# Wide attention: the softmax sums of a pair of heads gathered into one 128x128 square, inverted there, and spread back over 512 columns

**Trace summary.** The page is one execution under the profiler, slowest core; times in us unless marked ns, Lnnn a source line. Parts: engine busy times, 40 slices in busy tenths (PEclk is TensorE's granted clock), DMA queues, the critical chain, the costliest instruction groups (busy, mean ns, idle before and its releaser), DMA issues. The chain is left out here.

```text
span 2348.4 us, 42316 instructions
## 1 busy us (share of the span) xinstructions
PE 1978.3 (84%) x12666; PEld 995.4 (42%) x12666; DVE 1700.1 (72%) x3962; ACT 1051.8 (45%) x1981; POOL 642.6 (27%) x1132
## 2 busy tenths in 40 slices
PE   4688878868688898989898989859999999979996
PEld 2344444436434444444453534322333333237774
DVE  5577767757657777777868787677888888835666
ACT  1455545545244343434334333306666666644432
POOL 0122222225335554555445554500000000000000
PEclk8899999989799999999999999869999999999998
DMA  4300000000122222212222222100000000000000
GB/s 87 79 11 11 11 11 11 11 1 1 25 68 61 52 69 54 61 47 67 54 54 63 58 54 58 25 9 11 11 11 10 10 10 9 1 1 5 9 9 14
DMA packets 91745, 71.85 MB, mean 31 GB/s; under 512 B 22240, under 2 KB 89440, under 8 KB 91616
## 3 DMA queue, kind: packets, MB, share of 16 engines
q1 hardware_dynamic: 91616, 70.25, 12.2%
HBM read 8.60 MB, written 2.10 MB: 5 GB/s over the span
## 5 line engine op out<-in xcount | busy, mean ns | idle before, releaser
L498 ACT ACTIVATE last_probs<-banks 128x512 f32<-128x512 f32 x512 | 282.3, 595 | 158.2 <-PE banks L661 156.1
L1612 ACT ACTIVATE wide_probs<-banks 128x512 f32<-128x512 f32 (+1 forms) x384 | 200.9, 525 | 331.6 <-PE banks L1733 327.9
L372 DVE TENSOR_REDUCE last_neg_max<-banks 128x2 f32<-128x1024 f32 x256 | 309.2, 1221 | 51.8 <-PE banks L567 47.7
L1438 DVE TENSOR_REDUCE wide_neg_max<-banks 128x1 f32<-128x128 f32 (+3 forms) x512 | 229.2, 469 | 65.5 <-PE banks L1634 63.8
L498 ACT ACTIVATE first_probs<-banks 128x512 f32<-128x512 f32 (+1 forms) x384 | 190.3, 523 | 192.5 <-PE banks L661 191.7
L372 DVE TENSOR_REDUCE first_neg_max<-banks 128x2 f32<-128x256 f32 (+3 forms) x256 | 204.0, 821 | 80.7 <-PE banks L571 78.7
L1453 DVE RECIPROCAL wide_inverse<-banks 128x128 f32<-128x128 f32 x256 | 241.2, 945 | 9.7 <-PE banks L1657 9.4
L1733 PE MATMUL banks<-wide_q,wide_k 128*128 128x512 bf16 (+3 forms) x1024 | 204.9, 303 | 4.9 <-DMA wide_q<-wide_max_t 3.3
L661 PE MATMUL banks<-last_q_alone,last_qkt 128*128 128x512 bf16 x512 | 174.6, 386 | 15.3 <-ACT last_probs L498 7.5
L1646 PE MATMUL banks<-wide_probs,wide_v 128*64 128x512 f32 (+3 forms) x1024 | 180.8, 453 | 3.1 <-POOL wide_probs L1413 3.1
L567 PE MATMUL banks<-last_qkt,last_q_alone 128*128 128x512 bf16 x512 | 158.9, 393 | 16.1 <-DVE last_neg_max L372 9.9
(11 more groups left out here) (276 smaller groups left out, 3590.7 us busy)
## 6 DMA issues: line engine op xcount, KB each, us to landing
wide_q<-wide_part_high SPq DMA_DIRECT2D x128, 128.0 KB, 2.4
wide_k<-wide_part_high SPq DMA_DIRECT2D x256, 64.0 KB, 2.0
wide_q<-wide_part_low SPq DMA_DIRECT2D x128, 64.0 KB, 2.0
wide_k<-wide_part_low SPq DMA_DIRECT2D x128, 64.0 KB, 2.0
first_q_alone<-first_qkt SPq DMA_DIRECT2D x28, 128.0 KB, 2.5
last_q_alone<-last_qkt SPq DMA_DIRECT2D x28, 128.0 KB, 2.6
first_q_alone<-first_max_t SPq DMA_DIRECT2D x128, 2.0 KB
wide_q<-wide_max_t SPq DMA_DIRECT2D x128, 2.0 KB
```

The source lines that it names most:

```text
L372: nc.vector.tensor_reduce(s.neg_max[:, g, c, 2 * half:2 * half + 2], PS[:, bank:bank + 2, 0:keys], AX.X, ALU.max, negate=True).then_inc(s. ...
L498: nc.scalar.activation(s.probs[:, n % KEPT * GH + j, 0:width], PS[:, ST + j % 2, 0:width], ACT.Exp, scale=scale).then_inc(s.exp_done.sem, 1)
L1438: nc.vector.tensor_reduce(s.neg_max[:, p, c, a:a + 1], PS[:, n % 2, 0:P * (c + 1)], AX.X, ALU.max, negate=True).then_inc(s.row_max.sem, 1)
L1612: nc.scalar.activation(s.probs[:, sub, 0:width], PS[:, ST + i % 2, 0:width], ACT.Exp, scale=scale).then_inc(s.exp_done.sem, 1)
```

**Timings so far.**

| | before |
|---|---|
| time, median of three | 2354.6 us |
| profiled execution, its own time | 2350.18 us |
| its span, first to last instruction | 2348.4 us |
| PE matmul busy | 1978.3 us (84%) |
| DVE busy | 1700.1 us (72%) |
| ACT busy | 1051.8 us (45%) |
| POOL busy | 642.6 us (27%) |
| mean granted TensorE clock | 0.954 of full speed |

**Task.**

```python
def _L1_attn_ref(x, Wq, Wk, Wv, Wo, gamma, beta):
    q = jnp.einsum('bsd,hde->bhse', x, Wq)
    k = jnp.einsum('bsd,hde->bhse', x, Wk)
    v = jnp.einsum('bsd,hde->bhse', x, Wv)
    scores = jnp.einsum('bhse,bhte->bhst', q, k)
    scores = jnp.where(causal, scores / jnp.sqrt(jnp.float32(E)), -jnp.inf)
    attn = jax.nn.softmax(scores, axis=-1)
    out = jnp.einsum('bhst,bhte->bhse', attn, v)
    y = x + out.transpose(0, 2, 1, 3).reshape(B, S, H * E) @ Wo
    ... # layer norm of y with gamma, beta
```

**Change tried.** The two products with ones over 512 columns become eight products over 128 columns. Their weights are `head_rows`, in which head a has ones in every second of 32 columns; the product for columns c*128 to c*128+127 is set on partitions 32c to 32c+31 of the first 128 columns of bank 6, so that one 128x128 square holds all 1024 sums (each repeated 16 times). DVE inverts that square in one instruction, in sub 3. In sub 5 PE spreads it with four products, whose weights `spread_rows` pick for each 128 columns the two rows of the heads and repeat each on 64 partitions. ACT copies the 512 columns from bank 6 to `inverse`. The multiplication stays in sub 1. The selectors are made once, on POOL, before the first turn.

```diff
--- before.py
+++ after.py
@@ -1228,6 +1228,9 @@
         self.max_t = sb("max_t", [4, PAIRS, SEQ], BF16)
         self.probs = sb("probs", [P, nu * 2, SEQ])
         self.sums = sb("sums", [P, 2, 2, SEQ])
+        self.head_rows = sb("head_rows", [P, 2, QUAD])
+        self.spread_rows = sb("spread_rows", [P, TILES, P])
+        self.compact = sb("compact", [P, P])
         self.inverse = sb("inverse", [P, SEQ])
         self.y, self.y_norm = sb("y", [P, TILES, D]), sb("y_norm", [P, TILES, D])
         self.cleared, self.ready = sig("cleared"), sig("ready")
@@ -1245,7 +1248,9 @@
         self.scores, self.exp_done = sig("scores", PAIRS * nu * 2), sig("exp_done", PAIRS * nu * 2)
         self.added, self.sums_done = sig("added", PAIRS * 4), sig("sums_done", PAIRS)
         self.masked, self.pv_done = sig("masked", PAIRS * nu), sig("pv_done", PAIRS * nu)
-        self.inverted, self.out_t_ready = sig("inverted", PAIRS * TILES), sig("out_t_ready", PAIRS)
+        self.selectors_ready = sig("selectors_ready")
+        self.inverted, self.spread_done = sig("inverted", PAIRS), sig("spread_done", PAIRS)
+        self.inverse_kept, self.out_t_ready = sig("inverse_kept", PAIRS), sig("out_t_ready", PAIRS)
 
     NORMS = {(1, 5): "y_norm1", (2, 2): "y_scale", (2, 4): "y_norm2", (3, 0): "y_add", (3, 2): "norm", (3, 5): "xn"}
     AFTER = ["wo", "y_norm1", "y_scale", "y_norm2", "y_add"]
@@ -1308,6 +1313,7 @@
     scale = float(HD64) ** -0.5
 
     ST, OUT, SUMS, STAGE = 2, 4, 6, 7
+    SPREAD = 5
     FILLS = PAIRS * TILES * 2
     out_t = core.X1[:, :, :].rearrange("p (a c) d -> p a (c d)", a=PAIRS)
 
@@ -1425,7 +1431,20 @@
                 s.norm1.power(nc, pool, BATCH - 1)
                 s.norm2.power(nc, pool, BATCH - 1)
 
-            one_by_one(pool, lambda: s.norm.power(nc, pool, 0), turn, after)
+            def before():
+                s.norm.power(nc, pool, 0)
+                nc.gpsimd.memset(s.head_rows[:, :, :], 0.0)
+                nc.gpsimd.memset(s.spread_rows[:, :, :], 0.0).then_inc(s.selectors_ready.sem, 1)
+                pool.wait_ge(s.selectors_ready.sem, 1)
+                for a in range(2):
+                    nc.gpsimd.memset(s.head_rows[:, a, a::2], 1.0)
+                for c in range(TILES):
+                    rows = s.spread_rows[:, c, :].rearrange("p (a e) -> p a e", a=2)
+                    last = nc.gpsimd.affine_select(out=rows, in_=rows, compare_op=ALU.not_equal, fill=1.0,
+                                                   base=-QUAD * c, pattern=[[-1, 2], [0, HD64]], channel_multiplier=1)
+                last.then_inc(s.selectors_ready.sem, 1)
+
+            one_by_one(pool, before, turn, after)
 
         @block.vector
         def _(dve):
@@ -1443,29 +1462,26 @@
                     nc.vector.tensor_tensor(s.max_parts[:, p, :, :, 1], s.neg_max[:, p, :, :],
                                             s.max_parts[:, p, :, :, 0], ALU.subtract).then_inc(s.max_ready.sem, 1)
 
-            def invert(t, p, c):
-
-                first = isinstance(t, int) and t * PAIRS + p == 0
-                if c == 0:
-                    dve.wait_ge(s.sums_done.sem, s.sums_done.at(t, p + 1))
-                    if not first:
-                        dve.wait_ge(s.out_t_ready.sem, s.out_t_ready.at(t, p))
-                nc.vector.reciprocal(s.inverse[:, c * P:(c + 1) * P], PS[:, SUMS, c * P:(c + 1) * P]).then_inc(
-                    s.inverted.sem, 1)
+            def invert(t, p):
+
+                dve.wait_ge(s.sums_done.sem, s.sums_done.at(t, p + 1))
+                if not (isinstance(t, int) and t * PAIRS + p == 0):
+                    dve.wait_ge(s.spread_done.sem, s.spread_done.at(t, p))
+                nc.vector.reciprocal(s.compact[:, :], PS[:, SUMS, 0:P]).then_inc(s.inverted.sem, 1)
 
             def keep_products(t, p):
 
-                dve.wait_ge(s.inverted.sem, s.inverted.at(t, TILES * (p + 1)))
+                dve.wait_ge(s.inverse_kept.sem, s.inverse_kept.at(t, p + 1))
                 nc.vector.tensor_tensor(out_t[:, p, :], PS[:, OUT + p % 2, :], s.inverse[:, :], ALU.mult).then_inc(
                     s.out_t_ready.sem, 1)
 
             def finish_pair(pair, sub, t, kind):
 
-                back, c = {3: (1, 0), 4: (1, 1), 5: (1, 2), 0: (2, 3), 1: (2, TILES)}.get(sub, (0, 0))
+                back = {3: 1, 1: 2}.get(sub, 0)
                 if back and (pair >= back or kind != "first"):
                     t_of, p = (t, pair - back) if pair >= back else (t - 1, pair - back + PAIRS)
-                    if c < TILES:
-                        invert(t_of, p, c)
+                    if back == 1:
+                        invert(t_of, p)
                     else:
                         keep_products(t_of, p)
 
@@ -1544,10 +1560,8 @@
 
             def after():
                 chain = Chain(dve, s.link, counted[0])
-                invert(BATCH - 1, PAIRS - 2, TILES - 1)
                 keep_products(BATCH - 1, PAIRS - 2)
-                for c in range(TILES):
-                    invert(BATCH - 1, PAIRS - 1, c)
+                invert(BATCH - 1, PAIRS - 1)
                 keep_products(BATCH - 1, PAIRS - 1)
                 for name in s.AFTER:
                     step(chain, s.stage("after", BATCH), name, BATCH - 1, 0)
@@ -1599,6 +1613,13 @@
                 nc.scalar.activation(s.max_t[:, 0, :], PB[0:4, OUT, 0:SEQ], ACT.Copy).then_inc(s.first_max_kept.sem, 1)
                 keep_first_v(2)
 
+            def keep_inverse(t, p):
+
+                act.wait_ge(s.spread_done.sem, s.spread_done.at(t, p + 1))
+                if not (isinstance(t, int) and t * PAIRS + p == 0):
+                    act.wait_ge(s.out_t_ready.sem, s.out_t_ready.at(t, p))
+                nc.scalar.activation(s.inverse[:, :], PS[:, SUMS, :], ACT.Copy).then_inc(s.inverse_kept.sem, 1)
+
             def turn(t, kind):
                 stage = s.stage(kind, t)
                 for pair in range(PAIRS):
@@ -1613,13 +1634,16 @@
                                              scale=scale).then_inc(s.exp_done.sem, 1)
                         for name, ahead, p in s.beside(pair, sub, kind):
                             step(stage, name, t + ahead, p)
-
-            one_by_one(act, before, turn, lambda: None)
+                        if sub == SPREAD and (pair or kind != "first"):
+                            keep_inverse(t if pair else t - 1, (pair - 1) % PAIRS)
+
+            one_by_one(act, before, turn, lambda: keep_inverse(BATCH - 1, PAIRS - 1))
 
         @block.tensor
         def _(pe):
             pe.wait_ge(core.constants_ready.sem, core.constants_ready.per_turn)
             pe.wait_ge(core.weights_c.sem, core.weights_c.per_turn)
+            pe.wait_ge(s.selectors_ready.sem, 2)
 
             def row_scores(t, n, first):
 
@@ -1652,11 +1676,20 @@
 
                 pe.wait_ge(s.added.sem, s.added.at(t, 4 * (p + 1)))
                 if not (isinstance(t, int) and t == 0 and p == 0):
-                    pe.wait_ge(s.inverted.sem, s.inverted.at(t, TILES * p))
+                    pe.wait_ge(s.inverse_kept.sem, s.inverse_kept.at(t, p))
                 for a in range(2):
-                    last = nc.tensor.matmul(PS[HD64 * a:HD64 * (a + 1), SUMS, :], core.ones[:, 0:HD64],
-                                            s.sums[:, p % 2, a, :], start=True, stop=True)
+                    for c in range(TILES):
+                        last = nc.tensor.matmul(PS[QUAD * c:QUAD * (c + 1), SUMS, 0:P], s.head_rows[:, a, :],
+                                                s.sums[:, p % 2, a, c * P:(c + 1) * P], start=a == 0, stop=a == 1)
                 last.then_inc(s.sums_done.sem, 1)
+
+            def spread_inverse(t, p):
+
+                pe.wait_ge(s.inverted.sem, s.inverted.at(t, p + 1))
+                for c in range(TILES):
+                    last = nc.tensor.matmul(PS[:, SUMS, c * P:(c + 1) * P], s.spread_rows[:, c, :], s.compact[:, :],
+                                            start=True, stop=True)
+                last.then_inc(s.spread_done.sem, 1)
 
             def values(p, bank):
 
@@ -1748,10 +1781,13 @@
                                 products(t - 1, PAIRS * nu - 1)
                         if sub == 2 and (pair or kind != "first"):
                             sum_rows(t if pair else t - 1, (pair - 1) % PAIRS)
+                        if sub == SPREAD and (pair or kind != "first"):
+                            spread_inverse(t if pair else t - 1, (pair - 1) % PAIRS)
 
             def after():
                 products(BATCH - 1, PAIRS * nu - 1)
                 sum_rows(BATCH - 1, PAIRS - 1)
+                spread_inverse(BATCH - 1, PAIRS - 1)
                 step(s.stage("after", BATCH), "wo", BATCH - 1, 0)
 
             one_by_one(pe, before, turn, after)
```

**Predicted.** PE was taken to bound the wide attention, busy 88.9 us of 100. Per pair 0.93 + 0.1 - 0.66 = 0.37 us, over 64 pairs +24 us; the forecast was 2376 us, slower, range 2336 to 2416 us.

**Outcome.** New time over old: 1.0113, so slower.

The changed kernel takes 2384.14 us (median of four, 2378.78 to 2390.84) against 2356.23 us, a ratio of 1.0113 with a 95% interval of 1.0087 to 1.0138: slower by some 28 us. In the profiled executions the time lies in the changed block: from the first sum product of the wide attention to that of its last pair went 839.0 us before and 869.7 us after.

A forecast was written before the change was run, and what follows sets the result against it.

The forecast's parts named there:

- the spread and its wait: PE, sub 5: eight instructions of 0.116 us, 0.93 us a pair, plus about 0.1 us of waiting before the next scores.
- the relief of DVE: Three of four reciprocals removed: PE idles 29 us less behind DVE in 44 pairs, 0.66 us per pair.
- the rest: Gathering much as the old sums, 1.08 us; ACT's copy, 0.6 us, has room; making selectors and the shorter tail cancel.
- gathering: On PE: 16 short instructions on narrow weights, 0.9 us plus latency, much as the old sums' 1.08 us, more likely dearer.
- all 18.0 us before the plain scores: PE's idle time behind DVE before the plain scores, 18.0 us in 44 pairs, should go.
- 11 of the 49.1 us before the k products: PE's idle time before k products: mostly a fixed chain no reciprocal lengthens; 11 us of 49.1 counted as going.
- ACT's copy: The extra copy on ACT, estimated at 0.6 us a pair, falls on an engine with room.
- strongest way to the other side: Nearly all 67 us of PE waits per 44 pairs goes, 1.4 us per pair: near 2331 us; faster given 0.28.

**Why the prediction was right, and where its terms were not.**

The forecast was 2376 us, slower, within 2336 to 2416 us; measured were 2384.1 us against 2356.2 before. The direction and its reason were right: PE, which had no room, got more work than DVE's relief was worth to it. That the size came out too is in good part luck. The sum was +66 us for the spread and its wait, -42 us for the relief of DVE, nothing for the rest: +24, or 2378.6 us, of which the forecast kept a little clear. In the block that changed, from its first sum product to its last, the traces show another sum: relief -7 us, gathering -4 us, spread and copy +31 us, a reload of PE's loop +11 us, together 839.0 to 869.7 us (one trace each, so good to a microsecond or two). Relief and spread were each put some 35 us too large, and the two errors cancel.

- **The main cause: four spreading products a pair on the engine that has no room.** Without them and the copy behind them the kernel took 2340.9 us instead of 2384.1. They were put at 0.93 us plus 0.1 us of wait. That price was right: they hold back the next scores by 0.99 us, and done twice they lengthened a quiet pair (one with neither norm nor output projection beside it) by 0.89 us and the kernel by some 50 us. What the first spread adds is less, some 0.5 us a pair with the reload taken off. Before the change PE took 1.16 us there for products that take 1.02, so 0.14 us had been a wait already; and without the spread PE only waits for something else, 21.3 us in all for the transfer that brings the row maxima.
- **The gathering was taken to cost what the old sums did; it is cheaper.** The next scores start 0.58 us after it instead of 1.01. Sixteen instructions of 128 columns in 0.58 us is at most 0.036 us each, less than the 0.057 us of the narrow transposes from which the estimate came, so they seem to have overlapped. The Trainium skill ("TensorE: Matmul & The Clock Gate", Part 3: Packing small matmuls) says that products whose outputs lie on different groups of 32 partitions run side by side in the array; the 0.036 us agree, but no kernel here put the groups on the same partitions. Half of the gathering left out gave only 0.02 us a pair, most likely because an exponential holds the scores behind it. The 0.43 us show in the pair only where PE is its pace: with the spread left out a quiet pair stayed at 12.04 us, and in the block the gathering was worth 4.4 us.
- **The relief of DVE was put at 0.66 us a pair, 42 us in all; this step failed.** Three of four reciprocals taken out of the kernel before, with nothing else changed, left it at 2356.4 us against 2356.8, and shortened the block by 7.1 us, which idle times in the next block took back. The step counted PE's waits for DVE as if the reciprocals made them: all 18.0 us before the plain scores and 11 of the 49.1 us before the k products. With the reciprocals gone these waits fell by 6.4 us in the whole block, from 84.9 to 78.5. A quiet pair stayed at 12.04 us, and PE stood 0.87 us before its k products as before: that wait runs from PE's own q product through the ACT copy to the low part, and no reciprocal stood in it. In the changed kernel the k wait did fall by 11.9 us, near the 11 counted, but the wait for row maxima, which was to go, stayed (19.4 for 18.0 us). The one place of a turn that gained by the relief alone is the pair behind the output projection, where DVE has the norm of y to do: PE's waits for row maxima fell there from 2.74 to 1.21 us and the pair from 15.19 to 13.65 us. At the loop's end 1.0 to 1.4 us a turn went again: DVE stood idle there, while packets came through an instruction queue that is empty in the kernel before. What brings them is open.
- **Not in the sum at all: PE's loop outgrew what is kept of it, some 11 us.** A turn had about 610 product instructions and as many weight loads; the change makes it about 770 of each. Before, not one 16 KB packet of PE's instruction queue came between 880 and 1300 us; after, 31, nine in each turn, and at each of the five jumps back PE stands 1.6 to 2.2 us before the first scores. With half of the gathering products left out (64 of each fewer in a turn) packets and idle times were gone, the block was 11.1 us shorter and the kernel took 2372.3 us. With the spread left out instead, also 64 of each fewer, they were gone too, so neither kind of product brings them by itself; and with PE's turns written out, so that nothing jumps, the idle times were gone and the kernel took 2376.2 us. What the loop holds is thus the cause. The Trainium skill ("Runtime: NRT & Kernel Launch", Instruction fetch mechanics) states that instructions come in blocks of 16 KB, that PE holds 128 KB of them, and that a taken branch out of the held window has to wait for a fetch; the packets of 16 KB, the nine of them in a turn (144 KB) and the wait at the jump agree. The same section speaks of a window of two blocks, 512 instructions; here a loop of more than 1200 ran for 420 us with no packet, so for PE the measurement decides for more.
- **ACT's copy was said to have room, and had.** Cut to 32 of 512 columns it left the block within 2.3 us. (That kernel was 10 us slower as a whole, in the block behind, through idle times of DVE of 8.2 us.)

By the medians of the whole kernel the steps read relief 0, gathering 15.5 us less, spread, copy and reload 43 us more, which makes 28; but 11 of the 15.5 us lie outside the block, most of them an idle time of DVE that only the kernel with one reciprocal has. The forecast's strongest way to the other side, that nearly all of PE's waits behind DVE would go, is refuted by that same kernel.

**What to carry to other kernels.**

Before an engine's time is moved to another, take it away alone and see what that is worth: 182 us of reciprocals (64 times 2.85) off a DVE that was busy 77% of the block were worth 7 us there and nothing in the whole kernel, because PE's waits behind DVE were mostly the answer to PE's own work, not the queue. Here it paid at one pair in eight, where the waits were longer than in a quiet pair. A move onto the engine with the least idle time costs its full length once the small waits around it are used up, and its instructions count too: look at the instruction queues' packets in a loop that runs steadily. Where they start to come each turn, the loop no longer stays where it is kept; for PE each jump back then cost about 2 us here.

**What the runs showed of the hardware that was not expected.**

- A PE loop of about 770 product instructions and as many weight loads is loaded anew in every turn (nine packets of 16 KB); one of about 710 is not. The jump back then costs PE 1.6 to 2.2 us; without the reload PE showed no such time in this block.
- With one reciprocal instead of four, DVE's loop is shorter, and yet an instruction queue with packets of 8 KB, empty from 880 to 1300 us before, brings 17 there, as it does in the changed kernel. DVE then stood idle up to 3.07 us at its jump back, and the pair over it took 1.0 to 1.4 us more. So length alone does not say whether a loop is reloaded; what else does stays open, and that the queue is DVE's is inferred, not shown.
- Changes in one block moved idle times of DVE in the next, whose code was not touched: 8.2 and 8.3 us before one instruction in two kernels, 0.8 to 1.0 us in the others. In both kernels more packets of that queue came at this place (1766.9 and 1767.4 us in an idle time that ended at 1770.11 us). Its cause stays open. It is as large as what was to be measured, so that a difference of 10 us between two programs has to be placed in the trace before it is put down to the edit.
